# Spreading a rounded-apart maximum by one 24-column matmul a step instead of three of 8, with the sum moved to VectorE

## The edit

Per step one matmul takes all three parts as 24 columns and writes three separate results of 8 columns into `pm[:, 1]`, `pm[:, 2]` and `pm[:, 3]`. The addition of the three moves to DVE, as a `tensor_reduce` over them: in place of the copy to `mb`, and for the edges as an instruction of its own ahead of the subtraction, which then reads SBUF. `K` is the count of chained DVE steps of a body, one more now.

```diff
-                    K = 8
+                    K = 9
...
-                            do(dve.tensor_copy(mb[:, :, 1:GU + 1], pm[:, 1, :].rearrange("p (u h) -> p h u", u=GU)))
+                            do(dve.tensor_reduce(mb[:, :, 1:GU + 1], pm[:, 1:4, :].rearrange("p q (u h) -> p h u q", u=GU), AX.X, ALU.add))
...
-                            dve.tensor_tensor(w8[:, 0, :], sc[:, 0, :], pm[:, 2, :], ALU.subtract).then_inc(s["less_max"], 1)
+                            do(dve.tensor_reduce(w8[:, 0, :], pm[:, 1:4, :].rearrange("p q n -> p n q"), AX.X, ALU.add))
+                            dve.tensor_tensor(w8[:, 0, :], sc[:, 0, :], w8[:, 0, :], ALU.subtract).then_inc(s["less_max"], 1)
...
                             for j in range(GU):
-                                for q in range(3):
-                                    last = mm(pm[:, 1, j * H:(j + 1) * H], oh[:, b, j, :], rl[:, q, j * H:(j + 1) * H],
-                                              start=(q == 0), stop=(q == 2))
+                                last = mm(pm[:, 1:4, j * H:(j + 1) * H], oh[:, b, j, :], rl[:, :, j * H:(j + 1) * H])
...
                             for j in range(GU):
-                                for q in range(3):
-                                    last = mm(pm[:, 2, j * H:(j + 1) * H], ohT[:, b, j, :], mx[:, q, :, j + 1],
-                                              start=(q == 0), stop=(q == 2))
+                                last = mm(pm[:, 1:4, j * H:(j + 1) * H], ohT[:, b, j, :], mx[:, :, :, j + 1])
```

## The computation

```python
scores = einsum(h_src, attn_src) + einsum(h_dst, attn_dst)      # one per edge and head
scores = where(scores > 0, scores, 0.2 * scores)
amax   = maximum(segment_max(scores, dst), 0.0)                 # one per node and head
w      = exp(scores - amax[dst])
w      = w / (segment_sum(w, dst) + 1e-12)[dst]
out    = segment_sum(h_src * w[..., None], dst)                 # then residual and layernorm
```

## The kernel as it stood

| | |
|---|---|
| median of 3 runs | 1649.95 us (1648.71 to 1651.98) |
| the profiled execution | 1648.96 us, its span 1647.2 us |
| second layer's groups | about 1097 to 1600 us of the span |
| PE busy, whole span | 1421.7 us (86%) |
| DVE busy, whole span | 1109.4 us (67%) |
| matmuls of L1519 and of L1527 | 1056 each, 48 a group |

### One profiled run, no edit

One profiled execution on the slowest core, in us unless ns is written; L12 is line 12 of the kernel. 1 busy time (PEld: TensorE's weight loads), 2 busy tenths in 40 slices (PEclk: granted clock), 3 DMA queues, 4 the chain that ended last, 5 costly groups with the idle time before them and its releaser, 6 DMA issues. The chain is left out here.

```text
span 1647.2 us, 33100 instructions
## 1 busy us (share of the span) xinstructions
PE 1421.7 (86%) x8320; PEld 1005.6 (61%) x8321; DVE 1109.4 (67%) x2030; ACT 870.5 (53%) x2145; POOL 799.2 (49%) x809
## 2 busy tenths in 40 slices
PE   6979999999999999869999999858888888888872
PEld 2456777677667767625556788645555555555651
DVE  5369999999999999943444322336666676666667
ACT  2367777777777777601222222275555465555522
POOL 2046666666666666500000100077767767776633
PEclk9989999999999999989999999958777877777776
DMA  4256777767666767762000334333333333333451
GB/s 161 95 143 199 187 200 188 198 186 200 187 196 188 202 184 198 159 230 88 0 1 0 106 136 155 132 106 98 96 89 91 91 85 93 96 89 89 89 50 62
DMA packets 156731, 211.78 MB, mean 129 GB/s; under 512 B 65477, under 2 KB 116873, under 8 KB 156169
## 3 DMA queue, kind: packets, MB, share of 16 engines
q0 software_dynamic: 45056, 139.90, 31.8%
q1 hardware_dynamic: 108216, 64.97, 13.7%
q10 hardware_dynamic: 3408, 6.29, 1.0%
HBM read 181.66 MB, written 29.43 MB: 128 GB/s over the span
## 5 line engine op out<-in xcount | busy, mean ns | idle before, releaser
L640 POOL DMA_INDIRECT G<-A_table,ixr x352 | 391.9, 1113 | 202.8 <-DVE hb L682 96.2
L1236 POOL DMA_INDIRECT G<-L_table,ixr x352 | 359.5, 1021 | 150.4 <-issue 84.6
L1501 PE MATMUL pw<-G,ohf 128*128 128x264 f32 x704 | 299.2, 536 | 64.9 <-DVE G L1277 63.3
L778 PE MATMUL pz<-w1e,ep 128*128 128x512 f32 x704 | 235.2, 415 | 8.4 <-DVE G L674 7.8
L674 DVE TENSOR_TENSOR G<-pz,G 128x1024 f32<-128x1024 f32 x176 | 215.0, 1222 | 30.3 <-PE pz L780 16.6
L780 PE MATMUL pz<-B,ohT 128*128 x704 | 220.2, 394 | 0.0
L1501 PEld LDWEIGHTS pw<-G,ohf 128*128 128x128 f32 x704 | 146.6, 251 | 109.7 <-issue 49.4
L792 PE MATMUL pp<-hb,oh 128*128 128x512 f32 x616 | 174.3, 405 | 31.7 <-DVE hb L682 31.7
L682 DVE SCALAR_TENSOR_TENSOR hb<-G,hb 128x1024 fp32r<-128x1024 f32 x154 | 188.0, 1221 | 2.0
L737 ACT ACTIVATE hb<-G 128x1024 fp32r<-128x1024 f32 x154 | 161.1, 1046 | 2.9 <-DVE G L674 2.9
L792 PEld LDWEIGHTS pp<-hb,oh 128*128 128x128 f32 x616 | 110.1, 188 | 81.2 <-DVE hb L682 40.1
(11 more groups left out here) (213 smaller groups left out, 2033.9 us busy)
## 6 DMA issues: line engine op xcount, KB each, us to landing
ef<-in_efT SPq DMA_DIRECT2D x178, 128.0 KB, 3.3
L_table<-row SPq DMA_DIRECT2D x20, 1056.0 KB, 4.6
G<-A_table,ixr POOLq DMA_INDIRECT x352
G<-L_table,ixr POOLq DMA_INDIRECT x352, 2.8
A_table<-Ab ACTq DMA_DIRECT2D x20, 256.0 KB, 2.0
meta_b<-in_meta SPq DMA_DIRECT2D x184, 4.0 KB
xTs<-in_xT SPq DMA_DIRECT2D x1, 2560.0 KB, 10.0
xs<-in_x SPq DMA_DIRECT2D x1, 2560.0 KB, 19.1
```

The source lines that it names most:

```text
L640: pool.indirect_dma_start(G[:, j % GR, :], None, A_dram, bass.IndirectOffsetOnAxis(ap=ixr[:, j:j + 1], axis=0)).then_inc(g_in[j % GR], 16)
L778: mm(z, ep[:, j // CE % 2, j % CE * P:(j % CE + 1) * P], m.w1e[:, w, :], start=(w == 0), stop=False)
L1236: pool.indirect_dma_start(G[:, b, j, :], None, T_dram, bass.IndirectOffsetOnAxis(ap=ixr[:, b, j:j + 1], axis=0)).then_inc(g_in[b][j], 16)
L1501: last = mm(pw[:, j // 2 % 2, 0:ROW], ohf[:, 1 - b, j, :], G[:, 1 - b, j, :], start=(j % 2 == 0), stop=(j % 2 == 1))
```

## A guess before measuring

The chain through one group, PE's in the tail and DVE's after it, was taken as the bound. Instructions 0.85 plus clock 0.68 us, times 22 groups, gave 33.7 us off 1648.96: 1615.3 us, range 1597 to 1640.

## Timing with the edit

The edit saved 1.7% of the run time.

The changed kernel takes 1621.59 us (median of 4 runs, 1619.15 to 1624.70); the kernel before, on the same chip, 1649.33 (1648.42 to 1651.98). The ratio is 0.9832, 95% interval [0.9820, 0.9845] (square brackets hold such intervals from here on): 1.7% faster, 27.7 us, where 1615 was predicted. The number is close. The reason given for it holds only in part, as the experiments show. Where one execution of a kernel took over 1.5% longer than its fastest, it is left out of the ratio (this concerns one, in the run with the long burst).

What follows compares the result with a forecast made beforehand.

Steps and rivals of the forecast that it cites:

- if POOL's gathers turn out to set the pace: One of four listed signs that the prediction is wrong: POOL's gathers, not the chain through PE and DVE, pace the groups.
- The spacing in node_max, and both reduces: PE's 24-column matmuls 27 ns apart, a burst of 0.59 us; DVE's reduces of 384 elements 0.55 us each.
- node_max on PE: The shorter burst saves 0.80 us, of which 0.68 us a group reach the path; the register load stays 0.70.
- edge_max: Of 0.84 us saved on PE, 0.17 a group is left; the accumulate releases the reduce, subtraction at e + 1.30.
- I take 27: Assumed spacing in ns of the 24-column matmuls in both bursts, between 25 for 8 columns and 53 for 64.
- The bound of 53 ns: Dear-matmul case for both bursts: edge_max ends at e + 1.01, its sum -0.16; 0.18 us a group gained in all.
- The clock: The low stretch behind node_max costs 1.35 us a group; it stays away in half the groups, 0.68 us a group.
- POOL's floor: 16 gathers, their gaps and the index copy take 21.4 us a group, allowing at most 2.35 us, 52 us in all.
- Rival B: The clock's fall behind node_max goes altogether: 2.2 us a group, 48 us, time 1601; chance 0.17.
- A: Rival, instructions alone: the clock keeps its pattern, 18.7 us gained, time 1630; chance 0.25.
- C: Rival: dear matmuls or a dear reduce eat the gain; edge side loses 0.10 to 0.43, time 1636 to 1649; chance 0.09.
- D: Rival: longer PE idling after edge_max lowers the clock in the messages that follow; up to 23 us slower, 1672; chance 0.09.

Runs made afterwards that it cites:

- the run with the long burst: The changed kernel with each of node_max's 16 matmuls issued three times, 48 again; 1628.83 us, median of six runs (1618.36 to 1646.31), ratio to the kernel before 0.9878.
- after: The kernel with the whole change, both bursts in 24 columns and both reduces, against the kernel before; 1621.59 us, ratio 0.9832.
- the run with the columns in eights: The changed kernel with mx laid out by step, so that 8 heads lie together; 1618.97 us, ratio to the kernel before 0.9816.
- The run of the edge half alone: The kernel before with only edge_max in 24 columns and its reduce, node_max unchanged; 1647.85 us, ratio 0.9989.
- the last run: The kernel before, old 8-column bursts kept, with padding edges' sources apart, both register loads moved and the index copy early; 1589.38 us, ratio 0.9642.
- the kernel with the chain out of the way: The changed kernel with mx by steps, padding apart, fewer POOL waits and both register loads moved; 1614.38 us, ratio to the kernel before 0.9792.
- the early index copy: The changed kernel with mx by steps, padding apart, both register loads moved, POOL's index copy issued three gathers ahead; 1594.46 us, ratio to the kernel before 0.9663.
- node_max alone: The kernel before with only node_max in 24 columns and its reduce, edge_max unchanged; 1620.54 us, ratio 0.9823.

## Review

### Why the prediction was right in its number, and where it failed

Predicted was a period of 22.2 us, and 22.26 came. That it came so near is in part luck. Two terms of the sum were off in opposite directions (by sums, below). And a period of about 22.2 is what all kernels with the node half and the index copy in its old place have in common (22.03 to 22.35), the one with both register loads moved included. POOL's pace, 21.5 to 22.0 us by each kernel's own gathers, explains that better than a sum on PE's path. The prediction named this as a way to be wrong, "if POOL's gathers turn out to set the pace", and it came true. By its steps:

**The spacing in node_max, and both reduces: as predicted.** 16 matmuls 25 ns apart in the median (27 taken), a burst of 0.56 us (0.59); the reduces 550 and 558 ns (0.55), hidden at node_max. The Trainium skill's floor of about 25 ns ("TensorE: Matmul & The Clock Gate", "Wait — 56ns, not 53.3ns?") agrees with this row.

**node_max on PE: 0.68 us predicted, 0.47 measured.** I compare pieces with the same clock. A group of after with the fall takes 7.40 us less its edge burst of 0.90, so 6.50 from node_max's start to edge_max's; the earlier trace rows have 6.98. The message does start 0.68 earlier, 0.60 us behind node_max instead of 1.28, as the prediction put it. But the register load behind it, "stays 0.70", idles 0.86, and the target scores come 1.58 us behind that message's start instead of 1.36. There 0.2 us are lost.

**edge_max: a gain of 0.17 us predicted, a loss of 0.07 measured.** The term that failed is "I take 27": these matmuls stand 46 ns apart, because of the 34 bytes between columns (the run with the columns in eights has 25). The bound of 53 ns had covered it. With e for edge_max's start, as in the prediction, the burst ends at e + 0.90, so PE and not the accumulate releases the reduce, and the subtraction starts at e + 1.53 instead of e + 1.30. From e to the next L1269 it is 2.79 or 3.25 us in alternate groups, against 2.72 or 3.18 before. The run of the edge half alone is 0.1% faster all the same, with two fewer groups in which the clock falls. The Trainium skill ("SBUF — State Buffer", "Specifications (TRN2)") gives SBUF cachelines of 16 bytes, where "each cross to a new line pays a penalty". At 34 bytes every column is in a line of its own, and the two layouts here agree with the rule, 46 ns against 25.

**The clock: half of the falls predicted to go, 16 of 20 went.** The price, 1.35 us, was near: 6.50 us with the fall against 5.3 without (6.2 less 0.9) is 1.2. But the reason given, that the burst shrinks, is not shown: the run with the long burst keeps the fall away in 18 of 20 groups with a burst of 1.37 us, and the last run keeps it away with the old burst. And the count of falls that are left does not give the period: 4 of 20 and 9 of 20 go with the same one. The reading that fits, though no run singles it out: once the chain is ahead of POOL, a fall mostly takes up time in which the gather would have been waited for.

**POOL's floor: 21.4 us predicted, about 21.9 measured.** The prediction counted 0.2 us for the index copy, and left out that the next gather comes 1.17 us behind the one before the copy instead of 0.30. The earlier trace rows hold that gap in their idle time, mixed with waits for PE. Because of it the slack was 1.5 to 1.8 us a group, and not 2.35; the change used 1.44 of it. Rival B's 2.2 us a group could not be had with it. The cap is shown for the kernel with the chain out of the way, where the early index copy takes 0.91 us off the period. For after itself it rests on P, which stays within some 0.3 us over these kernels while their tails differ by 1.2; a kernel that is after with only the index copy early was not run. Nor is it a hard stop: with the long burst the gathers are shorter (0.989 us in the mean), POOL's own pace would be 21.5, and its waits for freed buffers are twice those of after (32.4 us between 1120 and 1520).

**The last group: not foreseen.** It takes 28.8 us instead of 24.7. The trace of before had the sign, the 1.0 us that L1313 waits for a gather in the earlier trace rows: all of it is in the last group.

The rivals: A falls, as the clock's pattern changed. Of C the edge half came true, with a loss of 0.07 us a group at the subtraction, but not its time, as node_max alone carries the gain. D falls: the clock of the groups rose from 0.78 to 0.87.

By sums: the instructions give 0.47 - 0.07 = 0.40 us a group at equal clock, not 0.85. Node_max's start to the next L1269 shrinks by 1.27 us in the mean, which leaves 0.87 to the clock, not 0.68; the rest of the group shrinks by 0.18. These are what the profiled execution of after happens to hold; in node_max alone the shares differ and the sum is the same.

### What to carry to other kernels

Before a chain is shortened, work out the pace of every engine that runs ahead of it from a stretch where that engine waits for nobody, its gaps between groups included: the smallest of these slacks, here 1.5 us, is the most that the chain can give back. Price a matmul by the distance of its columns as well as by their number. And when a shortened chain gains what was hoped for, move the other waits as well and take the change out again: here the moves alone reach 1589 us, and with the change (and mx by steps) 1594, with intervals that overlap.

### What the runs showed of the hardware that was not expected

- 24 bf16 columns 34 bytes apart cost a matmul 46 ns of spacing and 224 ns of duration (medians), 8 such columns 27 and 176 ns; 24 columns in runs of eight cost 25 and 173 ns.
- The gathers of the padding, while its indices all name one row of the table, land 4.7 to 9.3 us after their start; with the rows apart it is 2.7 to 3.3.
- A small copy on POOL between gathers takes 0.2 us and holds the next gather back 1.17 us when that gather needs it, 0.37 when it does not.
- One program ran between 1618 and 1646 us, its time rising as the mean granted clock fell from 0.934 to 0.907. What tips it was not settled.
